# Last six layers of a six-layer network in another order of steps: last block turned tile by tile, gathered rows mixed two steps ahead, folds moved, GpSimd waiting until its gathers land

### Which function is being tuned?

```python
x = x + L0_xattn(layernorm(x), ctx_1024, mask)      # 16 heads over up to 1601 rows, and a gated feed-forward
x = x + L0_attn(layernorm(x), wq, bq, ...)          # causal attention over 64 tokens
x = x + L0_ffn(layernorm(x), W_r, W_k, W_v, mu_r, mu_k)
#   xr, xk: x mixed with the token before; sigmoid(xr@W_r) * (square(relu(xk@W_k)) @ W_v)
x = x + L1_xattn(layernorm(x), ctx_1024, ids, pointers, Wqj, Wkj, Wvj, Wqi, Wki, Wvi, Wout, gain, council)
#   per token three rows of ctx_1024 are gathered; two softmaxes over the three (one over logic of the
#   scores) weigh them; (w0*cj + w1*ci) @ Wout.T * gain
x = x + L1_attn(layernorm(x), W_qkv, b_qkv, ...)    # attention over blocks of 64
x = x + L1_ffn(layernorm(x), W_fc, ...)             # ternary weights, exact gelu, layer norm inside
```

### Which lines change?

Besides the order, six things change. The last xout block leaves the loop and is written out tile by tile, with the turns of half 0 of a0 between its tiles. `norms` yields after each tile's statistics, so that they can stand between other work. `weigh` and `exp` of the second score block go ahead of `attn_out`'s turned values. `fold(0, 0)` moves behind `attn_out(0, 0)`, and the third fold uses the banks of half 0. Three ring slots are swapped. On POOL the second gather goes behind one more split, and each gather ends with a wait for its own transfers. The lists of the three engines carry the same new order; PE's is shown, with DVE's where it differs.

```diff
-                 ("win", "Wout"): 3, ("win", "Wvj"): 2, ("win", "Wvi"): 4,
-                 ("w1n", "q"): 1, ("w1n", "k"): 3, ("w1n", "v"): 5, ("w1n", "o"): 0,
+                 ("win", "Wout"): 1, ("win", "Wvj"): 2, ("win", "Wvi"): 4,
+                 ("w1n", "q"): 3, ("w1n", "k"): 1, ("w1n", "v"): 5, ("w1n", "o"): 0,
...
-            for e in range(6):
+            for e in range(5):
...
+            def last_block(others):
+                wait_split(pe, ("ff2", 3))
+                for t in range(T):
...
+                    for n, (l, r) in enumerate(passes):
+                        ins = pe.matmul(psum[:, t, :], l, r, start=False, stop=n == len(passes) - 1)
+                    ins.then_inc(group_ready, 1)
+                    if t in (5, 6):
+                        some(others, 2)
+                pe.drain().then_inc(block_used, 1)
+                run(others)
...
             def norms(name, h):
-                for _ in range(4):
+                for _ in range(HT + 3):
                     yield
...
-            aside = norms("a0", 1)
-            run(blend(turn_y("a0", 0), aside))
+            last_block(turn_y("a0", 0))
+            opening = heads(0, 0)
+            some(opening, 2)
+            abreast(opening, turn_y("a0", 1), 1)
...
-            abreast(heads(0, 0), turn_y("a0", 1), 1)
...
-            first_fold = fold(0, 0)
-            rest = itertools.chain(blend(norms("mix", 0), itertools.chain(turn_weight(("mixn", "r"), 1), turn_weight(("mixn", "k"), 1))),
-                                   turn_y("mix", 0), turn_weight(("mixn", "v"), 0), mixing(0), gate(0), squares(0), mix_out(0))
-            run(first_fold)
+            run(rest)
+            rest = itertools.chain(blend(norms("mix", 0), itertools.chain(fold(0, 0), turn_weight(("mixn", "r"), 1), turn_weight(("mixn", "k"), 1))),
+                                   turn_y("mix", 0), turn_weight(("mixn", "v"), 0), mixing(0), gate(0), squares(0))
             run(ending)
             abreast(soft(0, 1), rest, 3, False)
-            run(attn_out(0, 1))
-            run(blend(norms("mix", 1), rest))
-            run(blend(turn_y("mix", 1), norms("win", 0)))
-            run(blend(mixing(1), itertools.chain(turn_y("win", 0), logits(0, 0))))
-            run(blend(itertools.chain(gate(1), squares(1), mix_out(1)), itertools.chain(fold(1, 0), logits(0, 1))))
-            run(blend(itertools.chain(turn_weight(("win", "Wout"), 1), fold(2, 1)), logic(0), norms("win", 1)))
-            run(blend(itertools.chain(turn_y("win", 1), fold(3, 1), logits(1, 0), logits(1, 1)), combined(0)))
-            run(blend(win_out(0), logic(1)))
-            run(blend(combined(1), itertools.chain(norms("a1", 0), turn_weight(("w1n", "q"), 0), turn_weight(("w1n", "k"), 0),
-                                                   turn_y("a1", 0), turn_weight(("w1n", "v"), 0))))
-            run(blend(itertools.chain(win_out(1), norms("a1", 1)), itertools.chain(heads(1, 0), turn_weight(("w1n", "o"), 0))))
+            run(rest)
+            ending = attn_out(0, 1)
+            some(ending, 2)
+            moments = norms("win", 0)
+            abreast(mix_out(0), itertools.islice(moments, 4), 1)
+            run(moments)
+            some(ending, 2)
+            turned = turn_y("win", 0)
+            some(turned, 2)
+            run(ending)
+            run(blend(norms("mix", 1), turned))
+            ahead = logits(0, 0)
+            some(ahead, 2)
+            run(turn_y("mix", 1))
+            run(ahead)
+            some_mixed = mixing(1)
+            run(some_mixed)
+            run(gate(1))
+            run(fold(1, 0))
+            run(squares(1))
+            run(logits(0, 1))
+            run(blend(mix_out(1), turn_weight(("win", "Wout"), 1), logic(0)))
+            third = fold(2, 0)
+            some(third, 4)
+            run(norms("win", 1))
+            run(blend(turn_y("win", 1), third))
+            combining = combined(0)
+            abreast(itertools.chain(fold(3, 1), logits(1, 0), logits(1, 1)), combining, 1)
+            turned = itertools.chain(logic(1), combined(1))
+            ending = win_out(0)
+            some(ending, 1)
+            abreast(ending, turned, 3)
+            run(blend(norms("a1", 0), itertools.chain(turn_weight(("w1n", "q"), 0), turn_weight(("w1n", "k"), 0), turn_weight(("w1n", "v"), 0))))
+            run(blend(win_out(1), turn_y("a1", 0)))
+            run(blend(heads(1, 0), itertools.chain(norms("a1", 1), turn_y("a1", 1)), turn_weight(("w1n", "o"), 0)))
             bias_row(1, 0)
             scores(1, 0, 0)
-            rest = itertools.chain(turn_y("a1", 1), heads(1, 1))
-            some(rest, 6)
+            rest = heads(1, 1)
+            some(rest, 2)
...
-            abreast(attn_out(1, 1), rest, 1)
-            run(blend(ternary, norms("mlp", 1)))
+            moments = norms("mlp", 1)
+            ending = attn_out(1, 1)
+            some(ending, 2)
+            abreast(ending, itertools.islice(moments, 3), 1)
+            run(blend(moments, rest, ternary))
...
@@ DVE's list only @@
             ending = attn_out(0, 0)
+            weigh(0, 1, 0)
             some(ending, 1)
-            weigh(0, 1, 0)
...
+            combining = combined(0)
+            some(combining, 2)
+            abreast(itertools.chain(fold(3, 1), logits(1, 0), logits(1, 1)), combining, 1)
+            turned = itertools.chain(logic(1), combined(1))
+            ending = win_out(0)
+            some(turned, 4)
+            abreast(ending, turned, 3)
...
@@ POOL @@
                             .then_inc(win_loaded, 16)
+                pool.wait_ge(win_loaded, 16 * 3 * HT * (h + 1))
...
-                if e == W["win", "Wvi"]:
+                if e == W["w1n", "q"]:
                     pool.wait_ge(x_mixed, T)
                     gather(1)
```

186 lines of the change are left out of this document (122 added, 64 removed).

### Where does the old version spend its time?

One profiled execution on the slowest core, in us unless ns is written; L12 is line 12 of the kernel. 1 busy time (PEld: TensorE's weight loads), 2 busy tenths in 40 slices (PEclk: granted clock), 3 DMA queues, 4 the chain that ended last, 5 costly groups with the idle time before them and its releaser, 6 DMA issues.

```text
span 1545.0 us, 28260 instructions
## 1 busy us (share of the span) xinstructions
PE 1332.3 (86%) x10924; PEld 806.5 (52%) x10924; DVE 927.4 (60%) x2273; ACT 558.6 (36%) x1151; POOL 488.8 (32%) x424
## 2 busy tenths in 40 slices
PE   4789999999999999997997778597594979788998
PEld 2358888888844444443454553343343435454554
DVE  6758888888633335005375674937866356675761
ACT  3447777777732221000332251321203133243430
POOL 3004000000094445344063202227260029995300
PEclk9979999999999999999998889698697999879999
DMA  5112312122022113111001002103120001110000
GB/s 177 38 46 71 122 64 65 54 71 71 29 87 77 55 54 69 55 54 48 8 29 56 28 2 62 48 28 109 62 83 0 1 1 56 56 56 1 1 21 34
DMA packets 50429, 79.17 MB, mean 51 GB/s; under 512 B 13809, under 2 KB 14321, under 8 KB 50305
## 3 DMA queue, kind: packets, MB, share of 16 engines
q1 hardware_dynamic: 47296, 70.83, 14.2%
q0 software_dynamic: 1920, 6.29, 1.3%
q10 hardware_dynamic: 1088, 0.37, 0.1%
HBM read 75.38 MB, written 2.10 MB: 50 GB/s over the span
## 4 chain that ended last, share of the span: by engine, by line
PE 68%; DVE 24%; issue 4%; ACT 3%; POOL 1%; DVEq 0%; another core or an unknown queue 0%; POOLq 0%; ACTq 0%
PE psum L635 41%; PE psum L958 8%; PE psum L867 4%; PE psum L1264 4%; PE psum L644 3%; PE psum L857 2%; DVE big L2120 2%; DVE big L1879 1%; DVE side L1857 1%; DVE stats L1869 1%; DVE stats L2091 1%; PE psum L850 1%; PE psum L851 1%; PE psum L1252 1%; DVE big L1934 1%
## 5 line engine op out<-in xcount | busy, mean ns | idle before, releaser
L2828 POOL TENSOR_TENSOR ring_hi<-stage,small 128x512 bf16<-128x512 f32 x128 | 137.3, 1084 | 649.3 <-DVE big L2136 373.2
L635 PE MATMUL psum<-y_mem,ring_hi 128*128 128x512 bf16 x896 | 272.5, 386 | 21.3 <-DVE small L2604 9.1
L635 PE MATMUL psum<-ring_hi,y_mem 128*128 128x512 bf16 x576 | 173.1, 390 | 12.2 <-ACT ring_hi L1740 4.0
L635 PE MATMUL psum<-y_mem,ring_lo 128*128 128x512 bf16 x448 | 172.8, 386 | 0.0
L1349 ACT ACTIVATE big<-psum 128x400 bf16<-128x400 f32 (+2 forms) x232 | 124.2, 547 | 82.3 <-PE psum L635 40.0
L635 PEld LDWEIGHTS psum<-y_mem,ring_hi 128*128 (+1 forms) x896 | 87.5, 99 | 124.8 <-issue 26.3
L644 PE MATMUL psum<-ident,big 100*128 100x100 f32 (+1 forms) x416 | 64.1, 306 | 69.5 <-DVE big L1879 40.3
L635 PE MATMUL psum<-ring_lo,y_mem 128*128 128x512 bf16 x352 | 117.4, 385 | 0.0
L2831 POOL TENSOR_TENSOR ring_lo<-stage,ring_hi 128x512 bf16<-128x512 f32 x96 | 115.3, 1202 | 0.0
L635 PEld LDWEIGHTS psum<-ring_hi,y_mem 128*128 128x128 bf16 x576 | 57.5, 100 | 84.1 <-issue 10.6
L1349 ACT ACTIVATE y_mem<-psum 128x512 bf16<-128x512 f32 x64 | 37.0, 594 | 175.7 <-PE psum L644 175.3
(11 more groups left out here) (256 smaller groups left out, 2824.4 us busy)
## 6 DMA issues: line engine op xcount, KB each, us to landing
big<-in_ctx_dram SPq DMA_DIRECT2D x64, 200.0 KB
stage<-in_L_xattn_Wff_dram SPq DMA_DIRECT2D x12, 1024.0 KB, 5.4
ybuf<-in_L_ffn_W_fc_dram SPq DMA_DIRECT2D x16, 256.0 KB, 2.6
ybuf<-in_L_ffn_W_proj_dram SPq DMA_DIRECT2D x16, 256.0 KB, 2.9
stage<-in_L_ffn_W_fc_dram SPq DMA_DIRECT2D x4, 1024.0 KB, 5.2
stage<-in_L_ffn_W_proj_dram SPq DMA_DIRECT2D x4, 1024.0 KB, 5.2
stage<-in_L_xattn_Wout_dram SPq DMA_DIRECT2D x3, 1024.0 KB, 5.2
stage<-in_L_attn_W_qkv_dram SPq DMA_DIRECT2D x3, 1024.0 KB, 5.2
```

The source lines that it names most:

```text
L635: ins = pe.matmul(bank, l, r, start=n == 0, stop=n == len(passes) - 1)
L2828: pool.tensor_tensor(hi[:, k], src[:, k], zero, ALU.add).then_inc(pool_part, 1)
```

### How fast was the old version?

| | us |
|---|---|
| median of 3 runs (1540.54 to 1550.77) | 1542.27 |
| the profiled execution | 1546.87 |
| its span | 1545.0 |
| PE busy in the span | 1332.3 (86%) |
| DVE busy | 927.4 (60%) |
| ACT, POOL busy | 558.6, 488.8 |
| mean granted clock of TensorE | 0.934 |

### Did it help?

Change in run time: -4.2%.

| | before | after |
|---|---|---|
| median of the runs | 1542.28 us | 1479.2 us (1472.85 to 1492.03) |
| the profiled execution | 1546.87 | 1485.48 |
| its span | 1545.0 | 1483.7 |
| mean granted clock | 0.934 | 0.946 |

The ratio is 0.9578, with a 95% interval from 0.9509 to 0.9647: faster, by 4.2%. The same kernel in a second series of five runs (after_again) had a median of 1471.9 us and a ratio of 0.956 [0.9537, 0.9584].

The account below looks back on a forecast made before the run. PE, busy 86%, was taken to wait for DVE, the two taking turns. Gains of 12 + 3 + 55 + 11 = 81 us take the span from 1545.0 to 1464, a median about 1461 us; range 1432 to 1505.

Parts of the forecast that it names:

- A: Last xout block to heads(0, 0): a wait and its slow clock go; gain 12 us, bounds 8 to 16.
- B: scores(0, 1, 0) to squares(0): attn_out(0, 0) begins 11 us earlier, fold's products partly come back; gain 3 us.
- C: squares(0) to scores(1, 0, 0), 330.3 us: of 107 us lost, 52 stay; gain 55, bounds 30 to 75.
- D: heads(1, 1) to the last widen: three waits and two slow clocks go; gain 11 us, bounds 3 to 15.
- The largest cover: win_out(0), 20.8 us of products, now beside logic(1) and combined(1), leaving 2.5 us of wait at combined(1).
- signs of being right: Stretch near 275 us, clock over 0.9, no 128x4 DVE instruction over 2 us beside gathers, no combined(1) waits over 3.
- The price of a wait: After every PE wait of about 3 us or more, 2.5 us more are lost at the lower clock.
- That DVE keeps the pace (1498): DVE's chains of tiny instructions still stand behind each other; gain 44 us, near 1498; chance 0.2.
- That the wait does nothing (1486): The two long DVE stalls don't depend on POOL's rest or return elsewhere; gain 56 us, near 1486; chance 0.13.
- The slower one (1561): Tiny DVE instructions held until POOL rests, at norms(mlp) and elsewhere, cost 100 us; near 1561; chance 0.11.
- The rule weighed: If DVE waits at most one POOL instruction, the rest after gathers gives nothing back; by the rows it frees DVE.

Follow-up runs that it names:

- experiment 4: Kernel before with only the last xout block written out with turns inside, norms(a0) in steps and gamma behind heads(0, 0): 1535.3 us, ratio 0.9925.
- experiment 5: Changed kernel with POOL's split of Wqi held back until norms(mix, 0) has made its normed tiles: 1473.08 us, ratio 0.9563.
- after_both: Changed kernel with the split of Wqi held back and six POOL splits of the first layer's feed-forward stage made to wait: 1467.76 us, ratio 0.9488.
- experiments 6 and 10: Changed kernel, fold(0, 0) put back: 1477.63 us. Changed kernel with both POOL rests, plus old exp order or four steps beside soft(0, 1): 1469.31, 1468.77 us.
- experiment 7: Changed kernel with combined(1) put back behind win_out(0), beside the w1n turns and norms(a1, 0): 1480.45 us, ratio 0.9572.
- after_nowait: Changed kernel without POOL's wait behind the gathers: 1490.33 us, ratio 0.966.
- experiment 1: Kernel before with only POOL's wait for its own transfers added at the end of each gather: 1539.66 us, ratio 0.9974.
- after_foldfirst: Changed kernel with fold(0, 0) put back ahead of attn_out(0, 0)'s end: 1477.63 us, ratio 0.9552.

### Why was the prediction right, and where it was off?

The direction and the range held: 1479.2 us lies within 1432 to 1505, and 1471.9 too. The value of 1461 was 18 us too low, 11 by the second series. By the profiled span it is 19.7 us (1483.7 for 1464): 9.0 are steps of the sum (81 forecast, 72.0 measured), and 10.7 lie ahead of the last block, where no term stood. The median of four runs falls halfway between one near 1473 and the profiled one at 1485, which has the hold of 21.63 us in it.

**A (12 forecast, 11.9 measured).** The step held as put: no gamma in front of the first product, the turns inside the block, and 2.56 us of wait for norms(a0, 1) where 3 were left. By itself it shortened its stage by the same 11.9 us, of which 9.8 were left at the end (experiment 4).

**B (a gain of 3 forecast, a loss of 4.9 measured, 7.5 by the second profile of after).** This is the step that failed. The wait at attn_out(0, 0) was 6.2 us where 6.6 had been put, and the fold's wait of 3.81 us went. The failure is that the sum for B weighs the fold's products against PE's gaps alone: what POOL's splits do to DVE has no term in it, and is put at nothing without a reason. The split of Wqi, freed later by the moved fold, ran beside norms(mix, 0), and 3.7 to 6.3 us of B come from there (experiment 5). The prediction's reason for costing the swapped ring slots at nothing, a dozen products ahead of the first use, would not have found it: such a cover hides a split from PE, not from DVE. With the split out of the way B is 1.2 us longer than before, still not the 3 shorter.

A part of these last 4 us can be seen. PE's timeline in after inside soft(0, 1), then DVE's at the same place:

```profile
910.95 1.09 PE L644 MATMUL psum<-ident,o_mem 128*128 128x128 f32 x4 [6.39 <-DVE o_mem L2442]
```
```profile
908.00 1.41 DVE L2465 SCALAR_TENSOR_TENSOR o_mem<-big,cols,o_mem 128x512 f32<-128x512 f32 x2 [2.36 <-ACT o_mem L1699]
...
910.05 0.75 DVE L2442 TENSOR_TENSOR o_mem<-psum,small 128x256 f32<-128x256 f32 x2
```

PE waits 6.39 us (6.05 with the split held back) for the softmax's scaled values (L2442), which stand in DVE's queue behind the first steps of mixing(0), and these wait for ACT. In the kernel before, products of gate(0) stood ahead of the same turns (921.36), which did not wait. Four steps beside each of soft(0, 1) take this wait away, and the old order of exp takes the one at attn_out(0, 0) from 5.37 us in after_both to 1.88, but neither they nor the fold's place shorten B and C together (experiments 6 and 10). So where these 4 us of the forecast went isn't settled.

**C (55 forecast, 57.9 measured; 55.8 by the second profile of after).** The account was 107 us lost, 52 of it left; measured are 33.3 us of idle PE and 16 of slow clock (239.17 busy less the 223 of the work), 49.5. About 2 of the 16 are work: the turns of turn_y(a1, 1), 1.97 us in the kernel before, moved here from D. The forecast's parts were 31.5 and 20.

The single waits, forecast and measured: attn_out(0, 1) 3 and 2.95; turn_y(win, 0) 3 and 0.94; turn_y(mix, 1) 3.5 and 2.62; gate(1) 1.5 and 6.57; turn_y(win, 1) 3 and 3.87; combined(0) 3 and 3.65; combined(1) 2.5 and 7.52; the w1n turns 2 and 0.5. So most hold within 2 us, two are far too small, and short waits elsewhere were fewer than the 10 us kept for them.

The largest cover was over-valued: of the 26 us that the forecast found lost at combined(1), win_out(0) beside it gives back 7 to 9 in the new order (experiment 7). That the total comes out close is partly luck.

Of the signs of being right that it named for C, the length, the clock and the absence of a long 128x4 instruction came (1.2 us is the longest behind the last block); a wait of over 3 us at combined(1)'s turns was not to be, and one of 5.3 us is there.

The wait at gate(1) is again a split beside a chain on DVE. PE's timeline in after at gate(1), then POOL's with the gather and the split behind its wait, then DVE's with the steps of mixing(1):

```profile
989.52 0.59 PE L635 MATMUL psum<-ring_hi,big 128*128 128x512 bf16 x1 [6.57 <-issue]
```
```profile
972.19 0.95 POOL L2962 DMA_INDIRECT big<-in_ctx_dram,side  x1 [0.30 <-issue]
976.16 2.03 POOL L2932 TENSOR_TENSOR ring_hi<-stage,small 128x512 bf16<-128x512 f32 x2 [3.02 <-DMA big<-in_ctx_dram,side]
```
```profile
978.27 3.03 DVE L2465 SCALAR_TENSOR_TENSOR o_mem<-big,cols,o_mem 128x512 f32<-128x512 f32 x2 [2.93 <-ACT o_mem L1699]
981.22 1.64 DVE L2477 TENSOR_TENSOR big<-o_mem,big 128x512 bf16<-128x512 f32 x1
...
988.06 0.75 DVE L2465 SCALAR_TENSOR_TENSOR o_mem<-big,cols,o_mem 128x512 f32<-128x512 f32 x1
```

Beside the split mixing's instructions take 1.4 to 1.6 us, behind it 0.75 and 0.68. The forecast put this wait at "four mixing steps, 1.5", without the split that the wait behind the gather pushes onto them. In after_nowait the split is over before mixing(1) begins, its steps take 0.75 and 0.69 us, and PE waits 2.73 us at the same place:

```profile
984.98 0.38 PE L635 MATMUL psum<-ring_hi,big 128*128 128x512 bf16 x1 [2.73 <-issue]
```

So the wait behind the gather has a price too: the split that it delays costs nearly 4 us at gate(1).

**The price of a wait.** The 2.5 us of slow clock laid on each wait held as a sum in C: 20 forecast, 16 measured, 14 without the moved turns. In D it did not hold.

**D (11 forecast, 7.1 and 8.5 measured).** The waits that were to go are gone (5.59, 1.63 and 2.97 us), others came, and PE idles 21.0 us there in place of 27.9. PE's waits in D after, the three largest groups:

```profile
PE psum L635 <- DVE o_mem L2416: 6.2, 3, 2.3
PE psum L644 <- DVE big L1944: 4.2, 1, 4.2
PE psum L635 <- DVE o_mem L2435: 3.0, 1, 3.0
```

4.2 us (the second line) for norms(mlp, 0), and 9.2 us in two groups for DVE's part of the softmax. The 6.9 us less of idle time (5.4 by the second profile) are about what the forecast's waits give by themselves, 10.2 less 2 to 4. The term that was mis-sized is the 5 us for two slow clocks. PE was busy 141.62 us before and 141.43 after, though the turns of turn_y(a1, 1) have left this stage, and the clock fell from 0.88 to 0.85; in the second profile it is 138.64 us at 0.87. Why the clock stayed low there was not followed.

**The rivals.** That DVE keeps the pace (1498) fell: C gained twice the 30 us which that allowed. That the wait does nothing (1486) fell as a mechanism, but its price was close: with the wait taken out the kernel takes 1490.33 us. The slower one (1561) did not come: at norms(mlp, 0) beside the ternary cuts single tiny instructions lost 1 us at most, as in the earlier trace rows.

**The rule weighed.** By the Trainium skill, page "SBUF — State Buffer", section "Who interferes with whom", DVE and GpSimd share a port pair, and the engine that comes second is blocked for one whole instruction of the other. The runs agree in the small cases (0.99 us in experiment 5, 1.00 in experiment 1) and disagree in the holds of 8 to 22 us, which last through eight to some nineteen instructions of POOL. By the rule the rest of POOL was worth nothing; by the runs it is 17 to 21.5 us of B and C in this order.

### What carries over to other kernels?

A single tiny instruction of 9 or 16 us was in these traces the sign that two engines collided: look which engine's run ends at the same time, and give that one a rest before its next run, at a place where nobody queues behind it. A wait taken away is worth only what the order behind it can use, so price such an edit in the new order (17 to 21.5 us by the stages here) and not in the old (3 to 8). When a split or a copy is moved, ask not only whether its consumer is covered but also which chain of short instructions on the other engine it now runs beside.

### What did the runs show of the hardware beyond that?

- **A hold can last as long as the other engine's run.** DVE stood for 8.0 to 21.6 us on one instruction, of 128x4 or of 128x512, with one input in SBUF or with several, until POOL's run of splits ended. POOL's instructions kept their usual 1.03 and 1.14 us meanwhile. In other places beside splits of the same kind the two take turns, and then both are slower (mixing(1) of after: 1.4 to 1.6 us on DVE, and 1.48 and 1.60 us on POOL). What decides between the two isn't settled. A gather followed at once by splits led to a hold 8 times in 8, and a gather whose landing POOL awaited (2.5 to 3.1 us of rest) never in 20; but the hold at 433.03 in after had no gather ahead of it, so a gather isn't needed. Whether the rest or the landed transfer is what helps was not tried apart.
- **Two executions of one kernel differ by 10 us and more ahead of the changed stages** (last block at 711.5 and 699.9 us in after; 694.9 to 706.0 in kernels with the same code there). One of them shows a hold of 21.63 us: up to it the first profile of after runs within 0.5 us of the earliest (after_foldfirst), and behind it the last block is 16.6 us later. Others differ already at about 105 us, in the first layer, without an instruction of DVE over 3.2 us. The cause was not followed.
